# A transformer in one kernel: where the loads for a later attention head stand in the DMA queue

**Profiler page.** One profiled execution on the slowest core, in us unless ns is written; L12 is line 12 of the kernel. 1 busy time (PEld: TensorE's weight loads), 2 busy tenths in 40 slices (PEclk: granted clock), 3 DMA queues, 4 the chain that ended last, 5 costly groups with the idle time before them and its releaser, 6 DMA issues. The chain is left out here.

```text
span 6716.7 us, 170930 instructions
## 1 busy us (share of the span) xinstructions
PE 5676.3 (85%) x63620; PEld 3316.9 (49%) x63620; DVE 4291.5 (64%) x7318; ACT 2737.4 (41%) x5424; POOL 1259.1 (19%) x681
## 2 busy tenths in 40 slices
PE   7688888888997886988898989888997989678889
PEld 3244444444443553444444444545654555466655
DVE  5677777777884325878787878843254632699832
ACT  1066566666665121566665656651221111000011
POOL 1597700000000012000000000000131100477710
PEclk9799999999998897899999999998998999777789
DMA  6322200000001214100000000013101111000011
GB/s 181 116 66 68 68 18 30 18 29 19 28 8 44 91 53 151 30 18 28 20 26 22 24 24 19 18 32 92 47 16 43 38 49 31 30 19 19 16 40 31
DMA packets 217650, 288.51 MB, mean 43 GB/s; under 512 B 18210, under 2 KB 189220, under 8 KB 208164
## 3 DMA queue, kind: packets, MB, share of 16 engines
q1 hardware_dynamic: 199204, 246.14, 11.7%
q0 software_dynamic: 4064, 25.18, 1.1%
q10 hardware_dynamic: 13600, 6.56, 0.3%
HBM read 183.19 MB, written 94.11 MB: 41 GB/s over the span
## 5 line engine op out<-in xcount | busy, mean ns | idle before, releaser
L397 DVE TENSOR_REDUCE a_piece_max<-a_first_ps 128x1 f32<-128x512 f32 (+3 forms) x4608 | 2686.9, 639 | 825.6 <-PE a_first_ps L265 793.0
L357 ACT ACTIVATE a_exps<-a_second_ps 128x512 f32<-128x512 f32 (+3 forms) x4608 | 2283.0, 565 | 1447.5 <-PE a_second_ps L265 1436.0
L265 PE MATMUL a_first_ps<-a_k_rows,a_q_rows 96*32 96x512 bf16 (+3 forms) x18432 | 1923.5, 378 | 472.6 <-DMA a_q_rows<-a_shift_lo 327.9
L265 PE MATMUL a_second_ps<-a_q_rows,a_k_rows 98*32 98x512 bf16 (+3 forms) x18432 | 1868.1, 369 | 39.0 <-issue 28.2
L305 PE MATMUL a_acc_ps<-a_exps,a_v_cols 128*32 128x512 f32 (+3 forms) x9216 | 1240.0, 570 | 0.4 <-ACT a_exps L357 0.4
L265 PEld LDWEIGHTS a_first_ps<-a_k_rows,a_q_rows 96*32 96x32 bf16 x18432 | 649.1, 97 | 1009.2 <-issue 379.1
L265 PEld LDWEIGHTS a_second_ps<-a_q_rows,a_k_rows 98*32 98x32 bf16 x18432 | 687.2, 97 | 676.4 <-ACT a_exps L357 339.9
L930 POOL MEMSET m_spread<- 16x256 f32 x2 | 0.6, 301 | 3196.7 <-POOLq L2002 3196.7
L1076 PE MATMUL f_up_ps<-f_xt,f_wi 128*128 128x512 f32 x896 | 410.1, 601 | 6.0 <-DMA f_bias_out<-in_L_ffn_down_bias_dram 6.0
L305 PEld LDWEIGHTS a_acc_ps<-a_exps,a_v_cols 128*32 128x32 f32 x9216 | 359.4, 112 | 90.0 <-ACT a_exps L357 9.0
L1087 PE MATMUL f_y_ps<-f_wd,f_act_t 128*128 128x256 f32 x1792 | 392.1, 379 | 0.0
(11 more groups left out here) (216 smaller groups left out, 5562.7 us busy)
## 6 DMA issues: line engine op xcount, KB each, us to landing
v_cols<-p_v_tiles SPq DMA_DIRECT2D x16, 1024.0 KB, 6.8
a_v_cols<-v_cols SPq DMA_DIRECT2D x32, 512.0 KB
f_raw<-x SPq DMA_DIRECT2D x32, 512.0 KB, 4.5
q_parts<-p_parts SPq DMA_DIRECT2D x32, 384.0 KB, 2.7
k_parts<-p_parts SPq DMA_DIRECT2D x32, 384.0 KB, 2.6
a_q_rows<-q_parts SPq DMA_DIRECT2D x32, 384.0 KB
a_k_rows<-k_parts SPq DMA_DIRECT2D x32, 384.0 KB
x<-f_y SPq DMA_DIRECT2D x24, 512.0 KB, 3.2
```

Of the source, the lines that this page charges most:

```text
L265: done = pe.matmul(out[c:c + 32], left[:, c:c + 32], right, start=start, stop=stop, tile_position=(0, c))
L357: nc.scalar.activation(exps[:, t % NE, start:BANK], second_ps[:, t % NS, start:BANK], ACT.Exp, scale=HD ** -0.5).then_inc(exp_ready, 1)
L397: nc.vector.reduce_max(piece_max[:, qt, piece:piece + 1], first_ps[:, slot, 0:width], AX.X).then_inc(first_read, 1)
```

**Old kernel.**

- median of 3 runs: 6718.72 us (6717.84 to 6730.99)
- profiled execution: 6718.48 us, span 6716.7 us
- TensorE busy: 5676.3 us (85%)
- VectorE busy: 4291.5 us (64%)
- ScalarE busy: 2737.4 us (41%)
- L397, VectorE maximum of a first-pass piece: x4608, 2686.9 us busy, 825.6 us idle before, 793.0 us of it for TensorE
- L357, ScalarE exponential: x4608, 2283.0 us busy, 1447.5 us idle before, 1436.0 us of it for TensorE
- L265, TensorE first-pass scores: x18432, 1923.5 us busy, 472.6 us idle before

**Computes.**

```python
def _L0_attn_b_ref(x, W_Q, W_K, W_V, W_O):
    ...
    attn = jnp.einsum('bhqd,bhkd->bhqk', Q, K) * scale
    causal = jnp.tril(jnp.ones((Sx, Sx), dtype=bool))
    attn = jnp.where(causal, attn, jnp.asarray(-jnp.inf, dtype=attn.dtype))
    probs = jax.nn.softmax(attn, axis=-1)
    y = jnp.einsum('bhqk,bhkd->bhqd', probs, V)
    ...

x = x + _L0_attn_a_ref(_layernorm(x, axis=-1), ...)   # causal attention, with rotary q and k
x = x + _L0_ffn_ref(_layernorm(x, axis=-1), ...)
x = x + _L0_attn_b_ref(_layernorm(x, axis=-1), ...)   # causal attention
x = x + _L0_ffn_ref(_layernorm(x, axis=-1), ...)
x = x + _L1_attn_a_ref(_layernorm(x, axis=-1), ...)   # linear attention
x = x + _L1_ffn_ref(_layernorm(x, axis=-1), ...)
x = x + _L1_attn_b_ref(_layernorm(x, axis=-1), ...)   # attention over the heads of a token
x = x + _L1_ffn_ref(_layernorm(x, axis=-1), ...)
```

**Change tried.** In SyncE's program for a head, the wait for the product with v of the head before, and the seven loads of the head two further on, come behind the head's remaining stores of shift rows (parts 2 to 4) instead of ahead of them. All else is as it was.

```diff
             def step(h, loads, last):
+                for n in range(ready, len(MAX_PARTS)):
+                    store_shift(h, n)
                 if loads:
                     sp.wait_ge(pv_done, h.at(T, NE))
                     load(h.next(2))
-                for n in range(ready, len(MAX_PARTS)):
-                    store_shift(h, n)
                 store_out(h, 0)
                 if not last:
                     for n in range(ready):
```

**Forecast.** TensorE's wait for shift-row stores queued behind seven loads was taken to be on the path. Twenty heads at 16.2 us and eight at 7.6 us make 385 us saved: 6332 us predicted, range 6290 to 6392.

**Effect.** New time over old: 0.9426, so faster.

The kernel takes 6335.01 us (median of 4 runs, 6331.44 to 6339.05) where it took 6718.28 us (4 runs): a ratio of 0.9426, 95% interval 0.941 to 0.9443, 383 us less. The profiled execution has a span of 6332.4 us, against 6716.7 us.

A forecast was written before the change was run, and what follows sets the result against it.

The forecast's parts named there:

- The comparison of neighbours: Between second output stores of neighbouring heads: 113.1 us with loads, 96.9 us without; 16.2 us a head, wait plus restart.
- the list of waits: TensorE's first-pass matmuls stand 327.9 us, in 27 waits, until a store of shift rows has landed.
- twenty heads at 16.2 us: Loading heads in the two attention stages, each priced to save the 16.2 us between heads with and without loads.
- eight, at a loop turn, at 7.6 us: Loading heads that begin a loop turn: wait only 5.97 us, engines having already lost time there; priced at 7.6 us.
- The rival for a slower kernel: Loads in the head's dense middle outlast 62 us, delaying next head's first shift rows 18 us, say: 6770 us; slower 0.02.

**Why the prediction was right.**

**The main cause.** In the kernel before, a small store that TensorE came to need 17 us into a head (output store at 1145.43, standstill from 1162.9) stood in SyncE's queue behind seven loads that nobody needed for another head. The store was issued by 1157; in the trace's DMA packets its last two start at 1176.55 and 1176.57 us, just as the last packet of the loads ends, and TensorE went on at 1177.47, 30 us after the first load was issued, having stood still for 14.57 us. The later shift stores of the same head, with no load left ahead of them, landed 1.3 us after their issue. Putting the store ahead took the wait away: idle time before the first-pass matmuls fell by 328.0 us. TensorE's busy time fell by another 51.5 us for the same matmuls, with a mean granted clock of 0.928 instead of 0.909. The kernel went from 6718.28 to 6335.01 us; 6332 us was forecast.

**The comparison of neighbours held.** The forecast took 16.2 us a head from the kernel itself: 113.1 us between output stores with loads, 96.9 us in the head behind it without. Head by head, from the output stores of the two traces, the eighteen loading heads that begin neither a stage nor a loop turn saved 16.6 us on the mean (14.3 to 23.0). Such a difference holds the wait and what follows from it (the clock behind it), where the list of waits holds only the wait: 327.9 us alone would have given 6390 us.

**The sum was right in part by luck.** The forecast added twenty heads at 16.2 us and eight, at a loop turn, at 7.6 us, a price whose working it did not show: 385 us, against 383 measured. By the same output stores the eight saved 9.9 us each (7.2 to 12.4), 79.4 us where 60.8 was forecast. The first head of each stage, counted among the twenty, saved hardly anything: 5.4 us for both, where 32.4 was forecast. The eighteen others saved 297.9 us instead of 291.6. The mechanism was right and two of its sizes were not; their errors nearly cancel.

**The wait was the order, not the wait of SyncE.** SyncE's wait for the product with v and one load of 128 KB, put back ahead of the stores, cost nothing (6334.2 us). The loads put between the first store and the second moved the wait to the second store: 231.9 us in 28 waits, 6631.03 us. With the loads of one stage sent at the old moment by GpSimd's queue, no wait for the store was left in that stage (the kernel took 6417.31 us), but those loads also ran on more DMA engines and were over sooner, so this run does not tell the order from the length of the loads.

**What the forecast did not see: why the loads took so long.** It said only that they stand ahead of the store. Their length is not in proportion to their bytes. With the load of v, a quarter of the bytes, taken from in front of the store, the waits were still 271.9 of 327.9 us, and the kernel took 6675.02 us. With the order of before and the loads of q and k cut into pieces of 16 rows, so that the DMA share rose to 0.86, the waits were 7.5 us, and the kernel took 6379.94 us, 36 us of it gained by the first loads of the two stages, which were cut up as well. In the wait of the kernel before the share was 0.11 at 45 GB/s, an estimated 25 GB/s an engine from that row. The share was 0.19 from 1159 to 1163 us, three of 16 engines, and 0.13 from 1165 to 1173 us, two of 16, if each is busy throughout; the trace has three packets in flight for 96% of the first stretch and two for 98% of the second.

The Trainium skill ("DMA: Bandwidth & Descriptors", section "Why a DMA increments its semaphore by 16 and not by 1") says that a DMA from SyncE is split over the largest number of engines, up to 16, that divides the slowest dimension (longer than 1) of both sides, and that it takes the lowest-numbered ones. By that rule the loads that take three parts of q or repeat a part of k three times use 3 engines and those of two 2, with 560 KB of 2048 KB on each of the first two engines; at 25 GB/s that is an estimate of 23 us. The trace agrees in the counts, three engines and then two, and in the gain from the cut loads; from the first issue to the last packet the loads took 29 us.

**The rival for a slower kernel cost nothing.** It said that the loads, in the dense middle of a head, would last over 62 us and hold back the next head's first shift rows. They lasted 29 us, as before, from 1083.20 to the last packet at 1112.22. They did run past the issue of the next head's first store of shift rows (1109.24 to 1110.5), which landed 7.8 us after its issue instead of 1.4, but it is needed only in the next head, from 1145 on. TensorE was busy throughout.

**What to carry to other kernels.**

In one DMA queue a small store that an engine is about to need goes ahead of loads that are needed much later; look for a wait on a small transfer that lands much later than its like elsewhere. Look at the DMA engines' mean share in such a wait: a low, steady share with everything idle points to transfers that sit on few engines, and the layout of the loads is a second way out. Where the kernel has a stretch without the suspected cost, the difference between neighbours prices the change better than the list of waits, since it holds what follows the wait too.

**What the runs showed of the hardware that was not expected.**

The length of a load in the queue went by its shape more than by its size. One head's restart in TensorE's timeline of the kernel before, with all seven loads ahead of the store:

```profile
1177.47 0.62 PE L265 MATMUL a_first_ps<-a_k_rows,a_q_rows 96*32 96x512 bf16 x4 [14.57 <-DMA a_q_rows<-a_shift_lo]
```

In a like head of the kernel with the load of v moved behind the store the wait was 11.94 us: 512 KB of v added 2.6 us, 1536 KB of q and k made the rest.

Dense loads at a head's beginning, at a DMA share of 0.5 to 0.9, stop TensorE for up to 8 us at a time without a recorded releaser, both with the loads on GpSimd's queue and with the loads of q and k cut into pieces of 16 rows. The loads on few engines did not: in the kernel after TensorE stayed busy at 0.42 over 10 us. The trace points to TensorE's instructions, which also come by DMA. With the loads on GpSimd's queue, the DMA queues of 2963.7 to 2968.3 us, those of 2968.3 to 2969.7 us, and TensorE's restart (packets, MB, share of 16 engines):

```profile
q0 software_dynamic: 110, 0.67, 85.4%
q1 hardware_dynamic: 6, 0.01, 1.9%
...
q0 software_dynamic: 156, 0.15, 57.7%
q8 instruction: 1, 0.02, 5.9%
...
2971.25 0.61 PE L281 MATMUL a_first_ps<-a_k_rows,a_q_rows 96*32 96x512 bf16 x3 [7.26 <-issue]
```

TensorE had stood since 2963.99; the one packet of 16 KB on the instruction queue starts at 2968.32, takes 1.32 us, and TensorE goes on 1.6 us later. In the traces of these two kernels all 41 such waits of over 1.5 us end 1.2 to 2.1 us after a packet of that queue, of which there is one in some 12 us on the mean; the nine in the kernel before and the nine in the kernel after do so too. So these waits end with the arrival of instructions. That the dense loads held the packets back is read from the order in time alone; no run forced it, and it stays open.
